# Decoder layer on eight cores: the first head prepared alone, key rotation on GpSimd, context keys and values projected in one accumulation each

## The chip, the cores and the metric

The kernel runs on the 8 cores of one Trainium2 chip. Each core computes 256 of the 2048 tokens (half of one of four sequences) and nothing passes between cores. The metric is device time in microseconds of the slowest core.

## The reference

One decoder layer with a layer norm after each of three residual steps:

```python
x = layernorm(x + mla_attention(x))        # 16 heads, queries via a 192-wide, keys/values via a 128-wide latent, rope on 64 of 128
x = layernorm(x + cross_attention(x, ctx)) # 16 heads of 32; 48 main context rows, 16 "dca" rows with weights and norm of their own
x = layernorm(x + moe(x))                  # 8 experts of 256: 6 routed (softmax gate), 2 shared
```

In the cross attention the 64 context rows (256 wide) give keys and values: rows 0 to 47 by Wk and Wv, rows 48 to 63 by Wkv_dca. Keys are centred and scaled over the 32 elements of each head, with weight and bias of their group. The context doesn't depend on x, so keys and values can be made at any time before the cross attention.

## The kernel before, in words

Every product in high precision is three products of rounded parts: a tensor is split into hi (ScalarE, a copy that rounds) and lo (GpSimd or DVE, the difference), and `three` gives hi*hi, hi*lo, lo*hi. All engines run lists of instructions in the order of the program, with semaphores between them. Three phases follow one another: `attention_phase`, `cross_phase`, experts.

`attention_phase` has a start and 16 periods, one a head.

- **Start.** Nine products on the identity (WARM_UP, L503). `turn_x`, `keep_x` and `split_x` turn x block by block (4 of 128 tokens) and split it; `project_x` (L317) gives query latent, key latent and the 64 rotated key columns of each block; `root_mean_squares` on ScalarE and `scale` on DVE norm them. The latents are turned (L331 to L339) and split (L566 to L573, L818). `turn_k` on DVE (L803 to L808) rotates the keys; TensorE turns them (L345); they are split for head 0 and, by `copy_rotated_keys`, again for head 1 of the pair. `q_project` (L360) and `k_project` (L369) work on pairs of heads; the rotation of the queries (`turn_q`, L219 to L227) needs a swap of halves, by ScalarE for pair 0 (L604), by four DMAs for the others. `seed` (L324) puts x into the two output banks Y by a product in full fp32.
- **Period n** on TensorE (`period`): turn the probabilities of head n (`turn`, L398) and score head n+1 (`scores`, L384), block by block; `output(n-2)` (L432); `values(n-1)` (L422); `q_project` in even periods or `k_project` in odd ones for the pair n//2+2; `weigh(n)` (L411), which sums the latents into bank M. ScalarE has softmax (L641), the turned probabilities' hi (L648), `split_q`, `keep_q`, `keep_k`, `keep_latent` (L656) and the weight splits `split_qk`, `split_vo`. DVE has maxima (L842), scaling (L851), and the lo parts L856, L866, L861 (`ol_lo`, its last regular step of a head). GpSimd has q_lo (L232), wvo_lo (L1004), wqk_lo (L999) and `turn_q`.
- **Context.** `turn_ctx` turns the context once. `project_ctx(0..3)` (L454, L456) stand in periods 2 to 5: for keys, then values, once with the main weights and once with the dca weights, each one bias product and two full fp32 products over all rows; ScalarE masks the first result (L676), DVE adds the masked second one (L881). Both weight blocks (1 MB each) go through the buffer `stage`, which first holds x and at last Wq (`xwq`) of the cross attention. DVE centres the keys in period 4 (L912, L914), ScalarE squares them in period 5, the root is taken by ScalarE at the end of period 14 (L705, with a load of its function table) and DVE scales them in period 15. The columns of Wq are centred by DVE in periods 6, 8, 10, 12; v_wide, vb_hi and vb_lo come in periods 13 to 15.
- The end: output(15), then the layer norm with `sd` (L771, a square root).

## Time and profile before

| | |
|---|---|
| median of 3 runs | 278.47 us (278.08 to 279.0) |
| profiled execution | 278.7 us |
| its spans, 8 cores | 273.7 to 276.9 us; core 5 is the slowest and is the one profiled |
| busy on core 5 | PE 241.6 us (87%), DVE 210.6 (76%), ACT 165.5 (60%), POOL 142.9 (52%) |
| attention phase on core 5 | to about 166 us |

PE is TensorE's matmuls and PEld its weight loads, ACT is ScalarE, POOL GpSimd, SP the queue of the DMAs. A fp32 product leaves two records in the trace. In a timeline a row is: start in us, length in us (from the first to the last of equal instructions), engine, line, operation, output<-inputs, shapes, count, and in brackets how long the engine sat idle before it and what ended that. PEclk is the granted clock of TensorE as a share of 2.4 GHz.

### The profile page before, as it was taken

Reading aid. Unit: us, or ns where it says so; the run is one execution under the profiler, and the core shown is the slowest. Engines: PE = TensorE matmul, PEld = TensorE weight load, DVE = VectorE, ACT = ScalarE, POOL = GpSimd, SP = SyncE. Lnnn points to the kernel's source line nnn. Section 1 sums busy time; section 2 is a strip of 40 time slices with the busy share of each in tenths; the row PEclk is TensorE's granted clock in tenths of the full one; section 3 lists DMA queues with packets and bytes.
Section 4 is the critical chain, followed back from the end, with each engine's and each line's share of the span. In section 5 each row is a group of like instructions: output and inputs, shape, how many; then the busy total and the mean of one; then the engine's idle time right before and its main releaser. Section 6 shows DMA issues by size and latency. Waiting matters only on the chain. (4 is left out here: it accounts for less than half of the span.)

```text
span 276.9 us, 4335 instructions; the slowest of 8 cores (273.7 to 276.9 us)
## 1 busy us (share of the span) xinstructions
PE 241.6 (87%) x1477; PEld 206.2 (74%) x1477; DVE 210.6 (76%) x404; ACT 165.5 (60%) x338; POOL 142.9 (52%) x104
## 2 busy tenths in 40 slices
PE   5594967999799989998998799998879997999992
PEld 5593556787396868896877579966769996999991
DVE  2478898977549799999997454698735999998634
ACT  2368798975464949786967663556647254442442
POOL 4224248776156493979474556643501666645420
PEclk9599799999799999999999999999999999999998
DMA  7990106506207130304000404800022645643002
GB/s 164 271 330 7 49 25 202 153 17 209 92 14 245 53 118 1 114 2 114 0 2 1 151 2 162 292 15 0 0 86 96 227 128 225 236 112 140 2 0 76
DMA packets 10226, 28.61 MB, mean 103 GB/s; under 512 B 2614, under 2 KB 4918, under 8 KB 8924
## 3 DMA queue, kind: packets, MB, share of 16 engines
q1 hardware_dynamic: 10204, 28.33, 32.0%
q8 instruction: 12, 0.20, 0.3%
q14 instruction: 10, 0.08, 0.1%
HBM read 26.89 MB, written 0.52 MB: 99 GB/s over the span
## 5 line engine op out<-in xcount | busy, mean ns | idle before, releaser
L1004 POOL TENSOR_TENSOR wvo_lo<-wvo_raw,wvo_hi 128x1280 fp32r<-128x1280 f32 x8 | 23.6, 2952 | 17.3 <-ACT wvo_hi L630 17.3
L641 ACT ACTIVATE X<-X,neg_max 128x512 f32<-128x512 f32 x32 | 21.2, 663 | 16.9 <-DVE neg_max L842 16.1
L1632 PE MATMUL GU<-xT_hi,gu_hi 128*128 128x256 f32 x112 | 28.2, 284 | 1.9 <-issue 1.9
L1632 PE MATMUL GU<-xT_hi,gu_lo 128*128 128x256 f32 x112 | 28.0, 282 | 0.0
L1516 POOL TENSOR_TENSOR gu_lo<-gu_raw,gu_hi 128x1536 fp32r<-128x1536 f32 (+1 forms) x8 | 24.9, 3117 | 5.8 <-ACT gu_hi L1506 4.6
L856 DVE TENSOR_TENSOR pT_lo<-TR,pT_hi 128x512 fp32r<-128x512 f32 x32 | 21.8, 683 | 6.3 <-ACT pT_hi L648 6.1
L1899 POOL TENSOR_TENSOR fh_lo<-h,fh_hi 128x256 fp32r<-128x256 f32 x12 | 9.3, 772 | 30.4 <-DVE fh_hi L1782 30.4
L851 DVE TENSOR_SCALAR probs<-X,inv 128x512 f32<-128x512 f32 x32 | 24.0, 751 | 1.1
L1632 PEld LDWEIGHTS GU<-xT_hi,gu_hi 128*128 128x128 f32 x112 | 21.4, 191 | 2.6 <-issue 2.3
L232 POOL TENSOR_TENSOR q_lo<-q_rot,q_hi 128x512 fp32r<-128x512 f32 x8 | 10.3, 1282 | 24.6 <-ACT q_hi L612 24.6
L842 DVE TENSOR_REDUCE neg_max<-X 128x1 f32<-128x512 f32 x32 | 21.8, 680 | 1.2 <-PE X L384 1.2
L398 PE MATMUL TR<-ident,probs 128*128 128x128 f32 x128 | 19.4, 274 | 3.3 <-DVE k_lo L830 1.3
L1632 PEld LDWEIGHTS GU<-xT_hi,gu_lo 128*128 128x128 f32 x112 | 21.4, 191 | 0.2
L1534 DVE TENSOR_TENSOR dn_lo<-dn_raw,dn_hi 128x1024 fp32r<-128x1024 f32 x8 | 20.2, 2521 | 1.0 <-ACT dn_hi L1529 0.8
L411 PE MATMUL M<-pT_hi,c_hi 128*128 128x256 f32 x64 | 18.6, 291 | 2.2 <-DVE pT_lo L856 2.2
L398 PEld LDWEIGHTS TR<-ident,probs 128*128 128x128 f32 x128 | 15.0, 140 | 6.9 <-issue 3.9
L648 ACT ACTIVATE pT_hi<-TR 128x512 fp32r<-128x512 f32 x32 | 18.2, 595 | 3.1 <-PE TR L398 2.9
L411 PE MATMUL M<-pT_lo,c_hi 128*128 128x256 f32 x64 | 18.1, 282 | 0.0
L411 PE MATMUL M<-pT_hi,c_lo 128*128 128x256 f32 x64 | 18.0, 282 | 0.0
L1632 PE MATMUL GU<-xT_lo,gu_hi 128*128 128x256 f32 x112 | 18.0, 283 | 0.0
L1727 ACT ACTIVATE silu<-GU,bias 128x256 f32<-128x256 f32 x16 | 7.6, 474 | 16.4 <-PE GU L1632 16.4
L999 POOL TENSOR_TENSOR wqk_lo<-wqk_raw,wqk_hi 128x640 fp32r<-128x640 f32 x8 | 13.0, 1624 | 7.0 <-ACT wqk_hi L637 7.0
(374 smaller groups left out, 810.3 us busy)
## 6 DMA issues: line engine op xcount, KB each, us to landing
gu_raw<-in_wgu_dram SPq DMA_DIRECT2D x6, 1024.0 KB, 6.9
wvo_raw<-in_wvo_dram SPq DMA_DIRECT2D x8, 640.0 KB, 5.5
dn_raw<-in_wdn_dram SPq DMA_DIRECT2D x6, 512.0 KB, 4.9
wqk_raw<-in_wqk_dram SPq DMA_DIRECT2D x8, 320.0 KB, 6.8
stage<-in_xwkv_dram SPq DMA_DIRECT2D x2, 1024.0 KB, 7.1
stage<-in_x_dram SPq DMA_DIRECT2D x2, 512.0 KB, 9.0
stage<-in_xwq_dram SPq DMA_DIRECT2D x1, 1024.0 KB, 6.8
stage<-in_xwo_dram SPq DMA_DIRECT2D x1, 1024.0 KB, 4.9
```

The lines of the kernel that those rows point to most:

```text
L398: mm = pe.transpose(TR[t][:, k * P:(k + 1) * P], probs[:, t, k * P:(k + 1) * P], ident[:, :])
L411: mm = pe.matmul(latent, lhsT, rhs, start=k == 0 and i == 0, stop=k == TT - 1 and i == 2)
L641: act.activation(S[t][:, :], S[t][:, :], ACT.Exp, bias=neg_max[:, n % 2, t:t + 1], scale=1.0, accum_out=total[:, n % 2, t:t + 1]).then_inc ...
L648: act.activation(pT_hi[:, :, t * P:(t + 1) * P], TR[t][:, :].rearrange("p (k q) -> p k q", k=TT), ACT.Copy).then_inc(s["pT_hi_kept"], 1)
L842: dve.tensor_reduce(neg_max[:, n % 2, t:t + 1], S[t][:, :], AX.X, ALU.max, negate=True)\
L851: dve.tensor_scalar(probs[:, t, :], S[t][:, :], inv[:, n % 2, t:t + 1], None, ALU.mult)\
L856: dve.tensor_tensor(pT_lo[:, :, t * P:(t + 1) * P], TR[t][:, :].rearrange("p (k q) -> p k q", k=TT), f32(pT_hi[:, :, t * P:(t + 1) * P]), ...
L999: pool.tensor_tensor(wqk_lo[:, j % 2, :], wqk_raw[:, j % 2, :], f32(wqk_hi[:, j % 2, :]), ALU.subtract)\
L1004: pool.tensor_tensor(wvo_lo[:, j % 2, :], wvo_raw[:, j % 2, :], f32(wvo_hi[:, j % 2, :]), ALU.subtract)\
L1516: pool.tensor_tensor(gu_lo[:, k % 2, 0:POOL_D, 0:width(k)], gu_raw[:, k % 2, 0:POOL_D, 0:width(k)], f32(gu_hi[:, k % 2, 0:POOL_D, 0:width( ...
L1534: dve.tensor_tensor(dn_lo[:, k % 2, :, :], dn_raw[:, k % 2, :, :], f32(dn_hi[:, k % 2, :, :]), ALU.subtract).then_inc(s["dn_lo"], 1)
L1632: mm = pe.matmul(GU[k % 2 * HT + a][:, u * NQ:(u + 1) * NQ], lhsT, rhs, start=i == 0, stop=i == len(steps) - 1)
```

## The change

- 27 warm-up products in place of 9.
- x is put into the banks Y from its split parts (`xT_hi`, `xT_lo`, products with a rounded identity), so `stage` comes free after x is turned; the keys' weight block is fetched into it then, the values' block into a buffer of its own (`spare`), and `xwq` after the first projection.
- `turn_k` moves from DVE to GpSimd. Queries of heads 0 and 1 are rotated and split apart: head 0 by DVE, head 1 by GpSimd (`turn_first`, `rest_of_first`); `swap_first`, `keep_rotated_keys`, `keep_k(0)` go head by head. The rotated keys reach the second buffer by four DMAs in place of `copy_rotated_keys`. The load of the table for Exp now stands after `swap_first(0)`.
- The turned context is kept twice, with the other group's columns zero. `project_ctx(0)` (keys) stands ahead of the first scores, `project_ctx(1)` (values) in period 0, each one sum of a bias product and four fp32 products in bank M; `weigh(0)` waits for both to be copied. No masks, no merging on DVE. `weigh(0)` is issued ahead of `q_project(2)`, `k_project(1)` between the blocks of period 0.
- ScalarE has `keep_k(1)`, `split_vo(0)` and `split_qk(3)` in period 0. GpSimd copies `sel`, does c_lo after `split_qk(2)`, and takes the keys' root as a power (-0.5) in period 4; DVE centres them at the end of period 1 and scales them in period 5. v_wide, vb_hi, vb_lo move to periods 12, 13, 14. Wq is centred in periods 4 to 11, sums in even, differences in odd ones. ScalarE has no square root before `sd`.

```diff
-WARM_UP = 9
+WARM_UP = 27
...
-XWQ_PERIOD = 6
+KEYS_PERIOD = 1
+XWQ_PERIOD = 4
+VALUES_PERIOD = 12
...
             sp.dma_start(tab[:, :, :, :], dram["rope_T"]).then_inc(s["tab_loaded"], 16)
+            sp.wait_ge(s["xT_done"], TT)
+            sp.dma_start(xwk, dram["xwkv"][0]).then_inc(s["xwk_loaded"], 16)
             load_vo(0)
+            load_qk(2)
+            sp.dma_start(xwv, dram["xwkv"][1]).then_inc(s["xwv_loaded"], 16)
+            load_qk(3)
             load_vo(1)
-            load_qk(2)
-            load_qk(3)
+            sp.wait_ge(s["abT_lo_kept"], 5)
+            for part in (k_hi, k_lo):
+                for e, r in ((0, NOPE), (1, 0)):
+                    sp.dma_start(f32(part[r:r + ROPE, 1, e, :]), f32(part[r:r + ROPE, 0, e, :])).then_inc(s["k_copied"], 16)
             swap(1)
-            sp.wait_ge(s["seeded"], 1)
-            sp.dma_start(xwkv, dram["xwkv"][0]).then_inc(s["stage_loaded"], 16)
+            sp.wait_ge(s["kv_done"], 1)
+            sp.dma_start(stage[:, :, :], dram["xwq"]).then_inc(s["xwq_loaded"], 16)
...
-            def seed():
-
-                for u in range(QT):
-                    mm = pe.matmul(Y[u][:, :], ident[:, :], x_in[:, u, :], start=True, stop=False)
-                mm.then_inc(s["seeded"], 1)
+            def seed(u):
+
+                if u == 0:
+                    pe.wait_ge(s["ident_made"], 3)
+                    pe.wait_ge(s["xT_lo_kept"], QT)
+                for d in range(DT):
+                    for i, part in enumerate((xT_hi, xT_lo)):
+                        pe.matmul(Y[u][:, d * P:(d + 1) * P], part[:, d, u * P:(u + 1) * P], ident_r[:, :],
+                                  start=d == i == 0, stop=False)
...
+            def project_ctx(i):
+
+
+                if i == 0:
+                    pe.wait_ge(s["ctx_kept"], 2)
+                    pe.wait_ge(s["rows_kept"], 1)
+                    pe.wait_ge(s["sel_kept"], 1)
                     pe.wait_ge(s["small_made"], 3)
-                pe.wait_ge(s["stage_loaded"], 16 * (j // 2 + 1))
-
-                if j % 2 == 0:
-                    pe.wait_ge(s["k_lo_kept"], 2 * (j // 2 + 3))
+                    pe.wait_ge(s["xwk_loaded"], 16)
                 else:
-                    pe.wait_ge(s["q_kept"], j // 2 + 4)
-                pe.matmul(QK[:, :], sel[:, QT + j, :], rows[:, :], start=True, stop=False)
-                for k in range(CT):
-                    mm = pe.matmul(QK[:, :], ctxT[:, k, :], xwkv[:, k, j % 2, :], start=False, stop=k == CT - 1)
+                    pe.wait_ge(s["kv_kept"], 1)
+                    pe.wait_ge(s["xwv_loaded"], 16)
+                pe.matmul(context_bank[:, :], sel[:, QT + i, :], rows[:, :], start=True, stop=False)
+                for g in range(2):
+                    for k in range(CT):
+                        mm = pe.matmul(context_bank[:, :], ctxT[:, g, k, :], (xwk, xwv)[i][:, k, g, :], start=False,
+                                       stop=g == 1 and k == CT - 1)
                 mm.then_inc(s["kv_done"], 1)
...
             def period(n):
                 for t in range(QT):
                     turn(n, t)
                     if n + 1 < H:
                         scores(n + 1, t)
-                if 0 <= n - 1 - KV_PERIOD < 4:
-                    project_ctx(n - 1 - KV_PERIOD)
+                    if n == t == 0:
+                        k_project(1)
+                if n == 0:
+                    project_ctx(1)
                 if n >= 2:
                     output(n - 2)
                 if n:
                     values(n - 1)
-                after_ctx(n)
+                if n == 0:
+                    pe.wait_ge(s["c_split"], 2)
+                    weigh(0)
                 if n % 2 == 0 and n // 2 + 2 < PAIRS:
                     q_project(n // 2 + 2)
                 if n % 2 == 1 and n // 2 + 2 < PAIRS:
                     k_project(n // 2 + 2)
-                weigh(n)
+                if n:
+                    weigh(n)
 
...
             turn_key_latents()
+            turn_ctx()
             pe.wait_ge(s["abT_lo_kept"], 2)
             q_project(0)
-            turn_rotated_keys()
             pe.wait_ge(s["abT_lo_kept"], 3)
             k_project(0)
-            seed()
-            turn_ctx()
-            pe.wait_ge(s["abT_lo_kept"], 5)
+            turn_rotated_keys()
+            seed(1)
+            project_ctx(0)
             for t in range(QT):
                 scores(0, t)
             q_project(1)
-            k_project(1)
-            pe.wait_ge(s["c_split"], 2)
             for n in range(H):
                 period(n)
...
+            def keep_context(i):
+
+                act.wait_ge(s["kv_done"], i + 1)
+                act.activation((k_sel, v_sel)[i][:, :], context_bank[:, :], ACT.Copy).then_inc(s["kv_kept"], 1)
 
...
+                    keep_k(1)
                 if n % 2 == 0 and j - 1 < PAIRS:
                     split_q(j - 1)
                 if n + 1 < H:
                     softmax(n + 1, 0)
-                if n in (KV_PERIOD + 1, KV_PERIOD + 3):
-
-                    i = (n - 1 - KV_PERIOD) // 2
-                    act.wait_ge(s["kv_done"], 2 * i + 1)
-                    act.activation((k_sel, v_sel)[i][:, :], QK[:, :], ACT.Copy, scale=masks[:, 0:1])\
-                       .then_inc(s["kv_masked"], 1)
+                if n == 0:
+                    split_vo(0, 0)
+                    split_vo(0, 1)
+                    keep_context(1)
+                    split_qk(3)
...
+            act.wait_ge(s["abT_done"], 3)
+            for g, keys in enumerate((slice(0, MAIN), slice(MAIN, KEYS))):
+                act.wait_ge(s["padded"], 5)
+                act.activation(ctxT[:, g, :, :].rearrange("p k (c n) -> p k c n", c=2)[:, :, :, keys],
+                               S[1][:, 0:CT * P].rearrange("p (k c n) -> p k c n", k=CT, c=2)[:, :, :, keys],
+                               ACT.Copy).then_inc(s["ctx_kept"], 1)
+            keep_first()
+            swap_first(0)
+            act.activation(warm[:, 0:1], eps_a[:, 0:1], ACT.Exp)
+            keep_rotated_keys(0)
+            keep_k(0, (0,))
+            split_first(0)
+            swap_first(1)
+            keep_rotated_keys(1)
+            keep_k(0, (1,))
+            softmax(0, 0)
+            split_first(1)
+            softmax(0, 1)
+            keep_q(1)
+            keep_context(0)
+            split_qk(2)
             act.wait_ge(s["scaled"], QT + TT)
             act.activation(c_hi[:, :, :], qc[:, :, QR:QR + KVR], ACT.Copy).then_inc(s["c_split"], 1)
...
+                    dve.wait_ge(s["kv_parts"], 1)
+                    dve.tensor_reduce(k_var[:, 0, :], heads_of(k_sq), AX.X, ALU.add).then_inc(s["k_scaled"], 1)
+                if n == KEYS_PERIOD + 4:
+                    dve.wait_ge(s["k_scaled"], 4)
+                    dve.tensor_tensor(heads_of(k_sel[:, :]), heads_of(k_sel[:, :]),
+                                      k_var[:, 1, :].unsqueeze(2).to_broadcast([P, XH, HD]), ALU.mult)\
+                       .then_inc(s["k_scaled"], 1)
+                if n == 2:
+                    make_small()
                 c, odd = divmod(n - XWQ_PERIOD, 2)
                 if 0 <= c < DT and not odd:
-                    dve.wait_ge(s["stage_loaded"], 48)
+                    dve.wait_ge(s["xwq_loaded"], 16)
+                    sum_heads(heads_of(stage[:, c, :]), mean[:, 0:XH], s["centred"])
+                if 0 <= c < DT and odd:
                     less_means(heads_of(stage[:, c, :]), mean[:, 0:XH], s["centred"], 4 + 2 * c)
...
-            split_latents((0, 1))
-            turn_k()
-            split_latents((2,))
-            turn_q(dve, 0)
-            split_rotated_keys()
-            split_k(0)
+            split_latents((0, 1, 2))
+            turn_first(dve, 0)
+            split_rotated_keys(0)
+            split_k(0, (0,))
+            rest_of_first(dve, 0)
+            split_rotated_keys(1)
             row_max(0, 0)
+            split_k(0, (1,))
             row_max(0, 1)
             normalise(0, 0)
...
+
+                pool.wait_ge(s["pe_kept"], TT)
+                k1, k2 = qc[:, :, QR + KVR:QR + KVR + HALF], qc[:, :, QR + KVR + HALF:AW]
+                for j, (k, c) in enumerate(((k1, 0), (k2, 1), (k1, 1), (k2, 0))):
+                    pool.tensor_tensor(ktmp[:, j, :, :], k, ktab[:, :, c, :], ALU.mult).then_inc(s["k_rot"], 1)
+                pool.wait_ge(s["k_rot"], 4)
+                for c in range(2):
+                    o = c * ROPE
+                    pool.tensor_tensor(kpe[:, :, o:o + HALF], ktmp[:, 0, :, :], ktmp[:, 1, :, :], ALU.subtract)
+                    pool.tensor_tensor(kpe[:, :, o + HALF:o + ROPE], ktmp[:, 2, :, :], ktmp[:, 3, :, :], ALU.add)\
+                       .then_inc(s["k_rot"], 1)
+
             pool.memset(ident[:, :], 0.0).then_inc(s["ident_made"], 1)
             pool.wait_ge(s["ident_made"], 1)
...
             split_qk(0)
+            split_qk(1)
+            pool.wait_ge(s["context_loaded"], 80)
+            pool.tensor_copy(sel[:, :, :], sel_raw[:, :, :]).then_inc(s["sel_kept"], 1)
+            turn_k()
+            turn_first(pool, 1)
+            rest_of_first(pool, 1)
+            split_qk(2)
             pool.wait_ge(s["c_split"], 1)
             pool.tensor_tensor(c_lo[:, :, :], qc[:, :, QR:QR + KVR], f32(c_hi[:, :, :]), ALU.subtract)\
                 .then_inc(s["c_split"], 1)
-            split_qk(1)
-            take_rest_of_q(pool, 0)
-            split_qk(2)
...
-                    pool.wait_ge(s["kv_joined"], 2)
+                if n == KEYS_PERIOD + 3:
+                    pool.wait_ge(s["k_scaled"], 1)
+                    pool.memset(k_var[:, 2, :], -0.5).then_inc(s["k_scaled"], 1)
+                    pool.tensor_scalar(k_var[:, 1, :], k_var[:, 0, :], X_EPS, None, ALU.add).then_inc(s["k_scaled"], 1)
+                    pool.wait_ge(s["k_scaled"], 3)
+                    pool.tensor_tensor(k_var[:, 1, :], k_var[:, 1, :], k_var[:, 2, :], ALU.pow)\
+                        .then_inc(s["k_scaled"], 1)
...
```

## Rows read from the trace of the kernel before

**Rows 1.** Span of a core: us, mean granted TensorE clock.

```profile
core 6: 276.5 us, clock 0.972
```

**Rows 2.** Stretches of core 5: length, busy PE, PEld, DVE, ACT, POOL; clock; DMA; GB/s.

```profile
53.40:69.40 16.00, 16.00 (x91) 12.81 (x90) 12.25 (x23) 10.98 (x25) 9.81 (x7) 1.00 0.39 125
69.40:90.50 21.10, 18.57 (x92) 13.82 (x91) 14.40 (x27) 11.29 (x24) 9.97 (x6) 0.92 0.36 121
90.50:106.30 15.80, 14.42 (x91) 12.13 (x90) 14.15 (x26) 11.64 (x26) 10.00 (x6) 1.00 0.20 64
106.30:119.40 13.10, 12.95 (x84) 11.36 (x83) 12.54 (x24) 10.93 (x25) 10.46 (x7) 1.00 0.21 62
119.40:133.50 14.10, 13.31 (x85) 11.41 (x84) 13.54 (x26) 10.51 (x25) 10.12 (x7) 1.00 0.20 56
133.50:144.80 11.30, 10.29 (x63) 8.69 (x62) 11.09 (x23) 8.16 (x20) 8.26 (x4) 1.00 0.01 1
```

**Rows 3.** Timeline of TensorE, core 5, context projections of heads 2 and 4.

```profile
62.41 1.88 PE L456 MATMUL QK<-stage,ctxT 128*128 128x512 f32 x4
72.27 0.51 PE L454 MATMUL QK<-rows,sel 128*128 128x512 f32 x1 [1.85 <-DMA stage<-in_xwkv_dram]
```

**Rows 4.** Timeline of DVE, core 6, ol_lo of heads 3 and 5.

```profile
70.03 0.48 DVE L861 SCALAR_TENSOR_TENSOR ol_lo<-M,norm_w,ol_hi 128x256 fp32r<-128x256 f32 x1
88.58 0.48 DVE L861 SCALAR_TENSOR_TENSOR ol_lo<-M,norm_w,ol_hi 128x256 fp32r<-128x256 f32 x1
```

**Rows 5.** Timeline of DVE and TensorE, core 5, the start.

```profile
25.76 1.62 DVE L807 TENSOR_TENSOR kpe<-ktmp 128x128 f32<-128x128 f32 x1
37.57 1.23 DVE L952 TENSOR_TENSOR rows<-rows_raw,rows 6x512 fp32r<-6x512 f32 x1
...
23.34 0.38 PE L360 MATMUL QK<-qaT_hi,wqk_hi 128*128 128x256 f32 x1 [0.24 <-DVE qaT_hi L818]
27.63 0.66 PE L345 MATMUL TR<-ident,kpe 128*128 128x128 f32 x4 [2.84 <-DVE kpe L808]
33.23 0.47 PE L384 MATMUL X<-k_hi,q_hi 128*128 128x512 f32 x1 [0.38 <-issue]
```

**Rows 6.** Warm-up (timeline), then clock by stretch, core 5; columns as rows 2.

```profile
1.52 3.80 PE L503 MATMUL X<-ident 128*128 128x128 f32 x18 [1.52 <-POOL ident L1009]
...
14.00:15.00 1.00, 1.00 (x5) 1.00 (x4) 0.84 (x5) 0.77 (x2) 0.15 (x1) 0.50 1.09 175
74.00:75.00 1.00, 1.00 (x4) 0.48 (x2) 0.00 (x0) 0.00 (x0) 0.00 (x0) 0.50 0.06 16
```

**Rows 7.** Timeline of GpSimd, core 5, start and head 0.

```profile
33.98 1.57 POOL L999 TENSOR_TENSOR wqk_lo<-wqk_raw,wqk_hi 128x640 fp32r<-128x640 f32 x1 [0.85 <-ACT wqk_hi L637]
42.09 1.29 POOL L227 TENSOR_TENSOR q_rot<-q_cos,q_swap 128x512 f32<-128x512 f32 x1
```

**Rows 8.** Timeline of ScalarE, core 5, the start.

```profile
24.98 1.28 ACT L744 ACT_TABLE_LOAD   x1
26.28 0.20 ACT L744 ACTIVATE warm<-eps_a 128x1 f32<-128x1 f32 x1
27.05 1.74 ACT L604 ACTIVATE q_swap<-q_raw 32x256 f32<-32x256 f32 x4
29.92 1.20 ACT L621 ACTIVATE k_hi<-QK 64x512 fp32r<-64x512 f32 x2
```

**Rows 9.** Timeline of DVE, core 5, heads 0 to 7.

```profile
46.95 0.48 DVE L861 SCALAR_TENSOR_TENSOR ol_lo<-M,norm_w,ol_hi 128x256 fp32r<-128x256 f32 x1
98.67 1.80 DVE L914 SCALAR_TENSOR_TENSOR stage<-mean,stage 128x512 f32<-128x512 f32 x1
...
112.79 0.86 DVE L914 SCALAR_TENSOR_TENSOR stage<-mean,stage 128x512 f32<-128x512 f32 x1
```

**Rows 10.** Timeline of DVE and ScalarE, core 5, heads 14, 15 and the norm.

```profile
154.05 1.29 DVE L856 TENSOR_TENSOR pT_lo<-TR,pT_hi 128x512 fp32r<-128x512 f32 x2 [2.60 <-ACT pT_hi L648]
...
162.64 0.30 ACT L771 ACTIVATE sd<-mv,eps_a 128x1 f32<-128x1 f32 x1 [0.42 <-DVE mv L978]
```

More of the change, by code:

```diff
@@ L1049, in _ @@
                         .then_inc(kept["spread"], 1)
[L1050 to L1056 removed]
+                if n == VALUES_PERIOD + 2:
+                    pool.wait_ge(s["kv_parts"], 2)
+                    pool.wait_ge(kept["spread"], 1)
+                    pool.tensor_tensor(vb_lo[:, :, :, :], v_wide[:, :, :, :], f32(vb_hi[:, :, :, :]), ALU.subtract)\
+                        .then_inc(kept["spread"], 1)
+            for part, done, n, to in ((kT_hi, "kv_parts", 4, kept["kb_hi"]), (kT_lo, "k_scaled", 6, kept["kb_lo"])):
                 pool.wait_ge(s[done], n)
```

344 lines of the change are left out of this document (163 added, 181 removed).

## The prediction

> **What bounds the kernel now.** The spans of all cores come first. Core 5, profiled, is the slowest with 276.9 us, and the program took 278.7, 1.8 us around it; core 6 stands 0.4 behind [rows 1]. The chain of work that ended last only reaches back to 203.8 us, so it says nothing of the stage that is changed; there the busy time by stretch, a pair of heads a row, cut at the last DVE step of a head (ol_lo, L861), is the view to read [rows 2]. Length and the two busy columns, TensorE and DVE, are what counts. Heads 8 and 9 (106.3 to 119.4) are undisturbed: 13.1 us, TensorE busy 12.95 of them, DVE 12.5. That pair is the floor: TensorE sets it, and DVE has little room. Against it heads 2 and 3 take 16.0 us, heads 4 and 5 21.1 us. What lies between is the context projection: one fp32 product is two records of 0.47 us, 0.93 us here and 0.85 in steady flow [rows 3], two of them and a bias product make about 2 us in each of four periods. In head 4 TensorE first waited 1.85 us for the second weight block, whose buffer came free late, and its clock then was at 0.50 [rows 3, 6]. Core 6 took 18.5 us from ol_lo(3) to ol_lo(5) [rows 4], core 5 21.1, so 2.5 us of it are core 5's own. I price heads 4 and 5 by core 6.
>
> Ahead of the heads the start is a serial relay: TensorE projects x at clock 0.50 to 15 us [rows 6] and starts the query product at 23.34; DVE turns the keys until 27.5, one 128x128 operation of it taking 1.62 us while GpSimd is busy; TensorE waits 2.84 us for the turned keys; the first scores come at 33.23 [rows 5].
>
> **The sum, part by part.**
>
> *Warm-up, 27 products.* Nine took 3.80 us in 18 records [rows 6], 0.21 each. 54 come to 11.4 us at that rate and end at 13.0, after x has landed (its turning starts at 9.83); if the clock rises on the way, as it rose during the work that ended its low stretch at 15 us, to some 7.5, and end at 9.0. I take this. The low clock covered 9.8 to 15.0; at the high one the same work takes 2.6 us, and the splits of x on ScalarE and DVE set the pace instead. project_x ends at 18.7 (21.07 before): 2.4 us gained, none if the clock stays low, 1 lost if the warm-up ends at 13.0.
>
> *First head alone.* scale(3) now stands behind the row split of 1.23 us [rows 5] and ends at 20.35. The query product: 21.35 to 22.5. GpSimd turns the keys in eight 128x128 operations; a 128x512 one costs 1.29 there [rows 7], so 0.35 each with its start and 2.8 in all, from 20.0 to 23.0, beside the query product and costing nothing. ScalarE then has one chain with no gap: copy q 0.5, two swaps 0.87 (four were 1.74), table load 1.3 (hidden before, now on the path), rotated keys 0.6, keys 0.6, q_hi 0.35 [rows 8]: 27.0. q_lo on DVE: scores at 27.8, 5.4 us before their old place. The first context projection (a bias product of 0.23 and 4 x 0.85: 3.6 us) runs 24.1 to 27.7 on TensorE, under this chain, and just fits; were TensorE late, each us of it counts. The keys' weights are asked for at 12 us and some 1.0 MB lies in the queue ahead; about 18.5 is when they land, no wait.
>
> *Head 0.* Here the gain meets a new queue. Softmax of head 0 on ScalarE ends at 31.9, keep_q(1) 32.4, keep_context(0) 33.0, split_qk(2) 33.7. GpSimd's queue is fixed: wqk_lo(2) 1.57 waits for that, then c_lo 1.27 (128x512 too), then turn_q(1), 3 x 1.29 [rows 7]: q_rot at 40.4 (43.4 before). ScalarE's split_q(1) waits for it; queued behind it are softmax(1,0), both wvo_hi halves (1.35), and keep_context(1). TensorE has finished the value projection at 38.3, but weigh(0) writes the same bank and waits for keep_context(1). So ScalarE: 41.0, 41.9, 43.15, 43.7, and weigh(0) at 43.75 (44.69 before). TensorE has been idle 5.5 us by then; after its idle time between the warm-up and 9.83, and after the wait that ended at 72.3, its clock was at half [rows 3, 6]. At half speed weigh(0) and q_project(2) take 4.3 us in place of 2.6, keep_q(2) and keep_latent(0) follow, and ol_lo(0) starts at 49.2 where it was 46.95 [rows 9]: **2.2 us later**. With the clock kept, 0.5 later. Bounds: 5.4 earlier (all that the first scores gain, no new queue) to 4 later (half speed into head 1).
>
> *Heads 1 to 13.* The four half projections leave TensorE in heads 2 to 5 (7.7 us). Floor of a pair 13.1. DVE's 12.5 us in heads 8 and 9 hold one means-and-subtract of the xwq rows (0.68 + 0.86), so its own sum is 11.0. Beside it: the two merges go, the small constants (0.6) come to head 2, the k_sel centring to head 1, and the xwq means are taken after even heads and subtracted after odd ones, where GpSimd idles: the subtraction took 0.86 so and 1.80 beside GpSimd [rows 9]. Pairs then: heads 2 and 3 13.6 (16.0: -2.4); 4 and 5 13.1 (core 6: 18.5: -5.4); 6 and 7 13.6 (15.8: -2.2); 8 and 9 the same; 10 and 11 13.1 (14.1: -0.9); 12 and 13 10.9 (11.3: -0.4). Together **-11.3**. GpSimd gets pow and two small operations in head 4, on 16 elements; no row shows pow. Nearest rows: 0.20 for a tiny operation on ScalarE [rows 8], 1.29 for 512 elements on GpSimd [rows 7], the engine in question. I take 1 us, by the second, hidden in GpSimd's idle 3.4 us a pair; it can't gain. v_wide and vb move to heads 12 to 14, where GpSimd idles.
>
> *Heads 14 and 15.* ScalarE's vb_hi and table load leave head 14; DVE waited 2.60 us for pT_hi behind them [rows 10]. What is late next is TensorE's turning of probs (15,1), at 151.1: **-2.6**. DVE's k_sel scaling leaves too, but lay beside weigh(15): nothing.
>
> *What comes back.* With the square root gone from head 14, the next one is sd (L771), in the layer norm, where every engine waits. Its table load now falls just ahead of sd at 162.64, before which ScalarE idled 0.42 [rows 10]. From load to next operation is 1.3 us [rows 8]: 0.9 if it runs ahead of the wait, 1.3 if it stands behind. I take **+1.0**. The rows put the whole switch at 1.3 us. The Trainium skill (ScalarE: Activation LUTs, What ACT_TABLE_LOAD costs) puts a switch at about 2.66 us, a drain of 1.38 after the load; by it this term were 2.4 and the sum 1.4 us worse. After the load at 24.98 the next operation came 1.30 us later, and this decides [rows 8].
>
> *Nothing:* the seeds from the split x run between waits; the swap's DMAs stand behind four key copies on SP's queue (4 x 0.6 us), ended by 31.5, before q_kept(1) at 32.4; the later stages hold no edit but shift.
>
> Sum on core 6 as the typical core: +2.2 - 11.3 - 2.6 + 1.0 = -10.7; 276.5 - 10.7 = 265.8, with 1.8 around it 267.6. The median of the runs is 0.2 below the profiled one: **267.4 us**.
>
> **The rivals.**
> A. *The start keeps its gain.* ScalarE gets q_rot earlier, or the idle of TensorE is short. For: the first scores are 5 us ahead. Against: GpSimd's queue, whose order and durations are known. ol_lo(0) 2 to 3 us earlier than before: 267.4 - 4.7 = 262.7.
> B. *The pair floor isn't reached.* DVE has 13.2 us of work in heads 2 and 3 and 6 and 7; ScalarE and GpSimd hold each other up as after head 5. Each of six pairs 0.7 longer: 267.4 + 4.2 = 271.6.
> C. *It doesn't do what it says: the warm-up fails.* Low clock until 15 us or later, or products still running when x lands (13.0): start 2.4 to 5 later, 270 to 272.
> D. *Half speed in the heads: slower.* The place is TensorE after the idle in head 0. At half clock a pair costs 13 us more. Gain is used up once the low clock has cost 11 us, 22 us of dense work at half speed, nearly two pairs. 290 if it lasts three pairs. Against: after both dips clock 1.00 was back within 3.5 to 5.2 us of work [rows 3, 6]. The Trainium skill (TensorE: Matmul & The Clock Gate, What's actually happening) has the engine at 1.2 GHz after idling and at 2.4 GHz once busy again; the trace agrees (0.50, 1.00), which speaks against D lasting.
>
> **How the numbers follow.** Forecast (264.5 to 269.5) 0.45; A 0.22; B 0.13; C 0.08; no net change, from several losses together, 0.05; D 0.07. The range takes forecast, A, most of B and C: 261.5 to 272. A measurement tells about 0.3% (0.8 us). Faster 0.88, same 0.04, slower 0.08.
>
> **What will show it.** Right: clock 1.00 from 10 to 20 us; first scores near 27.8; q_rot(1) near 40.4, with ScalarE idle ahead of q_hi for 3 to 4 us and TensorE idle some 5 us ahead of weigh(0); ol_lo(0) near 49, ol_lo(5) some 40 later; pairs of 13 to 13.6 us; a table load just ahead of sd and none in head 14. Wrong: GpSimd's pow over 3 us, DVE waiting for k_scaled; clock under 1.00 in heads 1 to 3; a wait for the weights xwk ahead of the first scores.

## The result and the profile after

The changed kernel takes **269.74 us** (median of 4 runs, 269.55 to 271.92) beside 278.74 (278.08 to 279.19) for the kernel before on the same chip: a ratio of 0.970, 95% interval 0.966 to 0.974. That is 9.0 us less; the forecast was 267.4, 11.1 less. The result lies 0.2 us above the band of 264.5 to 269.5 that the main forecast had, and within the whole range of 261.5 to 272. In later experiments some runs had part of their cores at a lower clock through much of the span: such runs are left out of the times below, so that experiments 6, 8 and 12 give none, and of their traces only the other cores, called undisturbed, are compared.

The profiled execution took 269.55 us. Its spans by core, of which three lines stand here (the other five are 264.7 to 267.5):

```profile
core 0: 267.8 us, clock 0.974
core 2: 264.7 us, clock 0.989
core 6: 267.4 us, clock 0.977
```

The clock already says something: cores at 0.99 are 2 to 3 us shorter than those at 0.975. The pairs of heads on core 0, with the columns of [rows 2]: heads 2 and 3, 4 and 5, 6 and 7, and 12 and 13, each cut at the ol_lo of its last head (the two pairs between, left out here, take 13.2 and 13.1 us):

```profile
57.00:70.70 13.70, 12.94 (x84) 11.36 (x83) 13.41 (x26) 11.04 (x25) 9.55 (x6) 1.00 0.33 113
70.70:83.20 12.50, 12.50 (x84) 11.07 (x82) 12.26 (x25) 10.33 (x24) 9.55 (x7) 1.00 0.28 92
83.20:98.00 14.80, 13.35 (x87) 11.55 (x85) 14.21 (x26) 11.00 (x25) 13.63 (x10) 1.00 0.19 54
...
124.30:135.30 11.00, 10.55 (x68) 9.21 (x67) 10.41 (x22) 8.19 (x20) 8.27 (x5) 1.00 0.00 0
```

The two pairs that held the context projection fell from 16.0 and 18.6 us to 13.7 and 12.5 (core 6 in both kernels). One pair stands out: heads 6 and 7, 14.8, with GpSimd busy 13.63 of them. The start, timeline of TensorE on core 0 (start, duration, line, output and inputs; in brackets the idle time before and its releaser): the warm-up, the last product of project_x, the first scores.

```profile
1.52 7.90 PE L550 MATMUL X<-ident 128*128 128x128 f32 x54 [1.52 <-POOL ident L1062]
...
19.32 0.28 PE L350 MATMUL TR<-xwq_hi,wvo_lo 128*128 128x192 f32 x1
...
28.93 0.80 PE L429 MATMUL X<-k_hi,q_hi 128*128 128x512 f32 x1
```

Head 0, the timelines of GpSimd, ScalarE, TensorE and DVE on core 0:

```profile
40.18 1.26 POOL L237 TENSOR_TENSOR q_rot<-q_cos,q_swap 128x512 f32<-128x512 f32 x1
...
41.47 0.63 ACT L665 ACTIVATE q_hi<-q_rot 128x512 fp32r<-128x512 f32 x1 [3.87 <-POOL q_rot L237]
42.80 1.35 ACT L688 ACTIVATE wvo_hi<-wvo_raw 128x640 fp32r<-128x640 f32 x2
44.05 0.58 ACT L680 ACTIVATE rows_raw<-M 128x512 f32<-128x512 f32 x1
...
36.64 3.59 PE L503 MATMUL M<-spare,ctxT 128*128 128x512 f32 x8
44.78 0.55 PE L457 MATMUL M<-pT_hi,c_hi 128*128 128x256 f32 x1 [4.55 <-ACT rows_raw L680]
45.13 0.41 PE L457 MATMUL M<-pT_lo,c_hi 128*128 128x256 f32 x1
45.34 0.41 PE L457 MATMUL M<-pT_hi,c_lo 128*128 128x256 f32 x1
...
50.67 0.48 DVE L898 SCALAR_TENSOR_TENSOR ol_lo<-M,norm_w,ol_hi 128x256 fp32r<-128x256 f32 x1 [3.75 <-ACT ol_hi L714]
```

This is the queue that the prediction named. TensorE ended the value projection at 40.2 and waited 4.55 us for the copy rows_raw, which stood on ScalarE behind q_hi, itself held for 3.87 us by GpSimd's q_rot. Afterwards the products of weigh(0), from the second on, start 0.21 us apart, where 0.12 is the spacing at the high clock (experiment 2); the stretch 44.8 to 49.2 shows clock 0.50.

Where the 9.1 us of core 6 went (276.5 [rows 1] to 267.4), cut at its ol_lo rows:

```
stretch of core 6         before    after   change   forecast
start to ol_lo(0)          47.5      50.8     +3.3      +2.2
ol_lo(0) to ol_lo(13)      95.3      84.6    -10.7     -11.3
ol_lo(13) to ol_lo(15)     12.8      11.1     -1.7      -2.6
ol_lo(15) to the end      120.9     120.9      0.0      +1.0
sum                       276.5     267.4     -9.1     -10.7
```

### The profile page after: what moved, and what is told of

Read it like the earlier page. It is cut to its first block and busy times, and to the rows that moved or that the text cites. A ratio compares the mean times of both kernels' runs of the same rounds, so it can differ in the third digit from the quotient of the medians.

```text
span 267.8 us, 4431 instructions; the slowest of 8 cores (264.7 to 267.8 us)
## 1 busy us (share of the span) xinstructions
PE 241.5 (90%) x1523; PEld 210.7 (79%) x1523; DVE 202.3 (76%) x392; ACT 161.9 (60%) x336; POOL 151.9 (57%) x120
## 5 line engine op out<-in xcount | busy, mean ns | idle before, releaser
L1696 PE MATMUL GU<-xT_hi,gu_hi 128*128 128x256 f32 x112 | 29.2, 292 | 2.1 <-issue 2.1
L1696 PE MATMUL GU<-xT_hi,gu_lo 128*128 128x256 f32 x112 | 28.9, 289 | 0.0
L699 ACT ACTIVATE X<-X,neg_max 128x512 f32<-128x512 f32 x32 | 21.1, 660 | 12.8 <-DVE neg_max L879 12.5
L1696 PEld LDWEIGHTS GU<-xT_hi,gu_hi 128*128 128x128 f32 x112 | 22.2, 198 | 2.8 <-issue 2.5
L1696 PEld LDWEIGHTS GU<-xT_hi,gu_lo 128*128 128x128 f32 x112 | 22.2, 199 | 0.2
L1598 DVE TENSOR_TENSOR dn_lo<-dn_raw,dn_hi 128x1024 fp32r<-128x1024 f32 x8 | 18.2, 2270 | 1.8 <-ACT dn_hi L1593 1.6
L457 PE MATMUL M<-pT_hi,c_lo 128*128 128x256 f32 x64 | 18.6, 291 | 0.0
L457 PE MATMUL M<-pT_lo,c_hi 128*128 128x256 f32 x64 | 18.6, 291 | 0.0
L1696 PE MATMUL GU<-xT_lo,gu_hi 128*128 128x256 f32 x112 | 18.4, 287 | 0.0
L457 PEld LDWEIGHTS M<-pT_hi,c_hi 128*128 128x128 f32 x64 | 12.7, 198 | 7.0 <-issue 5.3
L1570 ACT ACTIVATE gu_hi<-gu_raw 128x1024 fp32r<-128x1024 f32 (+1 forms) x8 | 11.9, 1481 | 8.4 <-DMA gu_raw<-in_wgu_dram 8.4
```

Of the source, the lines that this page charges most:

```text
L457: mm = pe.matmul(latent, lhsT, rhs, start=k == 0 and i == 0, stop=k == TT - 1 and i == 2)
L699: act.activation(S[t][:, :], S[t][:, :], ACT.Exp, bias=neg_max[:, n % 2, t:t + 1], scale=1.0, accum_out=total[:, n % 2, t:t + 1]).then_inc ...
L1570: op = act.activation(gu_hi[:, k % 2, rows, 0:width(k)], gu_raw[:, k % 2, rows, 0:width(k)], ACT.Copy)
L1598: dve.tensor_tensor(dn_lo[:, k % 2, :, :], dn_raw[:, k % 2, :, :], f32(dn_hi[:, k % 2, :, :]), ALU.subtract).then_inc(s["dn_lo"], 1)
L1696: mm = pe.matmul(GU[k % 2 * HT + a][:, u * NQ:(u + 1) * NQ], lhsT, rhs, start=i == 0, stop=i == len(steps) - 1)
```

## The experiments

The kernel before was run beside experiments 1 to 4 on their chip and took 278.8 us there, as above, so their times can be set beside 269.74. The medians over the eight cores for the changed kernel, for comparison below: project_x's last product at 19.0 us (20.7 in the kernel before), first scores 28.7 (33.1), ol_lo(0) 50.2 (47.1), and x1, the first normed output on DVE (the row spare<-Y,mv,rs in experiment 6), 152.7 (162.0). Behind x1 both kernels take 112.9 us on a core that keeps the high clock in the expert stage, and up to 1.9 more on one that doesn't (experiment 5), so what is gained in the heads is best read at x1.

### 1. The value projection's copy first

On ScalarE in head 0:

```diff
                 if n == 0:
                     keep_k(1)
+                    keep_context(1)
...
                     split_vo(0, 1)
-                    keep_context(1)
```

> The changed kernel with one copy moved: on ScalarE in head 0 keep_context(1) stands right behind keep_k(1), ahead of split_q(1). Theory (the order on ScalarE holds weigh(0)): the value projection ends near 40.4, its copy runs at 40.4 to 41.0 in ScalarE's idle 3.87 us ahead of q_hi, and weigh(0) starts near 41.1 where it was 44.78. TensorE's wait falls from 4.55 to under 1 us; if the low clock comes from that wait, weigh(0) and q_project(2) run at the high clock (2.6 us in place of 4.7) and end near 43.8. ol_lo(0) then waits for keep_q(2), which stands behind softmax(1,1) on ScalarE: near 46.5 in place of 50.67, 4 us earlier. What is late next is GpSimd's q_rot, q_lo and wvo_lo, unchanged (wvo_lo ends at 47.1), needed by values(0) only in head 1: so 2.5 to 4 of the 4 us reach the end, 266 to 267 us. Rival 1 (GpSimd's queue sets the place anyway): ol_lo(0) earlier, but ol_lo(1) and ol_lo(2) where they were; under 1 us in all, 269. Rival 2 (the dip comes whatever TensorE waits): clock 0.5 in the rows of weigh(0) still, ol_lo(0) near 48.5, 267.5 us.

267.77 us, 2.0 less than the changed kernel, where the theory had 266 to 267; median ol_lo(0) 47.7, 2.5 earlier, and x1 2.6 earlier. Core 0, ScalarE and TensorE:

```profile
39.39 0.60 ACT L680 ACTIVATE rows_raw<-M 128x512 f32<-128x512 f32 x1 [2.68 <-PE M L503]
...
40.13 0.35 PE L457 MATMUL M<-pT_hi,c_hi 128*128 128x256 f32 x1 [0.78 <-ACT rows_raw L680]
44.33 0.36 PE L399 MATMUL QK<-qaT_hi,wqk_hi 128*128 128x256 f32 x1 [2.53 <-DVE k_lo L874]
```

weigh(0) comes 4.6 us earlier (0.9 of it because the first scores of this core did), and behind it a second wait of 2.5 us shows, for k_lo: DVE had split_k(1) behind normalise(1, 0), which waits for the softmax behind q_rot. On three of eight cores the clock still fell there (ol_lo(0) 48.5 to 48.8), on five not (46.8 to 48.0). The order on ScalarE held weigh(0); GpSimd's queue didn't take its place.

### 2. The wait filled with products

Ahead of weigh(0) on TensorE:

```diff
+                    pe.wait_ge(s["pT_lo_kept"], QT)
+                    for _ in range(17):
+                        pe.matmul(TR[1][:, :], cT_hi[:, 0:P], cT_hi[:, :], start=True, stop=True)
```

> The changed kernel with 17 products of 512 columns (0.235 us each at the high clock, 4.0 us) added on TensorE between the value projection and weigh(0), written to the free bank TR[1] and read by nobody. Nothing else moves: weigh(0) still waits for keep_context(1), which comes at 44.6. Theory (the low clock comes from the idle TensorE, and is a price of its own): records of weigh(0) are 0.12 us apart where they were 0.21, weigh(0) and q_project(2) take 2.6 in place of 4.7 us, ol_lo(0) stands near 48.6 (50.67 before), 2 us earlier, and 1.5 to 2 of it reach the end: 267.7 to 268.2. Rival (the clock falls for another reason, or the rate is set by something else): spacing 0.21 again, ol_lo(0) at 50.7, 269.7. Second rival (the products run late themselves, and hold weigh(0)): weigh(0) after 45.0.

267.09 us (266.95 to 267.52, 3 runs); ol_lo(0) at 48.4 in the median, 1.8 earlier, x1 1.9 earlier, and no core with a clock under 1.00 in the place. The rest of the 2.6 us lies behind x1, where only two cores show the low clock in the expert stage and five did in the changed kernel. TensorE, core 0:

```profile
39.09 4.44 PE L540 MATMUL TR<-cT_hi 128*128 128x512 f32 x17
44.24 0.36 PE L457 MATMUL M<-pT_hi,c_hi 128*128 128x256 f32 x1 [0.71 <-ACT rows_raw L683]
44.44 0.28 PE L457 MATMUL M<-pT_lo,c_hi 128*128 128x256 f32 x1
44.55 0.28 PE L457 MATMUL M<-pT_hi,c_lo 128*128 128x256 f32 x1
```

weigh(0) waits for the same copy as before, but from the second on its products are 0.12 us apart. So the low clock is a price of its own, 1.8 us at ol_lo(0), beside the wait.

### 3 and 4. The warm-up alone

> The changed kernel with WARM_UP = 9 as before, all else changed. Theory: the low clock comes back over the turning and the projection of x; project_x ends near 21.1 to 21.5 (19.6 with 27), first scores near 30.7 (28.93), and 1.5 to 2.4 us of it reach the end: 271.3 to 272. Rival 1 (what follows is held by GpSimd's queue, which starts at softmax(0)): as much, since that queue waits for ScalarE's chain too; so a smaller loss at the end, under 0.8 us, would mean another wait on the way that is not bound to the projection (for instance the landing of the second half of x, or split x). Rival 2 (warm-up does nothing): project_x ends at 19.6, no change.

> The kernel before with WARM_UP = 27 alone. Theory: the low clock of 9.8 to 15 us goes; project_x ends near 19.0 (21.07 before on core 5), the first scores come 1.5 to 2.4 us earlier than 33.23, and the same 1.5 to 2.4 us reach the end of the program: 276.3 to 277.0 (278.5 before). Rival (DVE's chain of key rotation, which runs until 27.5, and GpSimd's order absorb it): under 0.7 us, 278.

With 9 the changed kernel's project_x ends at 20.7 in the median and the first scores come at 30.3: 1.7 and 1.6 us later; the median span is 1.2 longer, the time 272.6 (272.0 to 273.5), 2.9 more and over the 271.3 to 272 expected: the slowest core, 0 with 270.9, kept the low clock until just ahead of its ol_lo(0) at 52.8, and its head 2 then took 7.2 us in place of 6.4. With 27 the kernel before has 19.1 and 31.6, 1.6 and 1.5 earlier; its time, 278.0 (275.5 to 279.6, ratio 0.995, interval 0.988 to 1.001), doesn't resolve a gain. The term is 1.6 us, not 2.4. What takes the rest is not isolated; the trace shows TensorE of the changed kernel waiting 0.67 and 0.42 us for the transfers while it turns x (core 0).

### 5. The wait in the expert stage filled

TensorE waits 1.9 us ahead of gate_up(3, 0) in both kernels. In the changed one the products behind it run at the low clock on five of eight cores, as on core 0:

```profile
219.93 0.53 PE L1696 MATMUL GU<-xT_hi,gu_hi 128*128 128x256 f32 x1 [2.12 <-issue]
220.25 0.42 PE L1696 MATMUL GU<-xT_hi,gu_lo 128*128 128x256 f32 x1
220.47 0.41 PE L1696 MATMUL GU<-xT_hi,gu_hi 128*128 128x256 f32 x1
```

```diff
             def gate_up(k, a):
+                if k == 3 and a == 0:
+                    pe.wait_ge(s["silu_done"], HT * (k - 2) + a + 1)
+                    pe.wait_ge(s["h_done"], HT * (k - 2) + a + 1)
+                    for _ in range(14):
+                        pe.matmul(GU[k % 2 * HT + a][:, 0:NQ], xT_hi[:, 0, 0:P], xT_hi[:, 0, :], start=True, stop=True)
```

> The changed kernel with 14 products of 256 columns (0.12 us each, 1.7 us) added on TensorE ahead of gate_up(3, 0) in the expert stage, in the 1.9 us in which it waits there in both kernels; result read by nobody. Theory (the low clock of 218 to 223 us on five of eight cores after that wait costs each some 1.7 us): no core shows a clock under 1.00 between 215 and 225, all spans lie within 1 us of the shortest ones, 264.7 to 265.7, and the slowest core falls by 1.5 to 2: 267.5 to 268.2 us. Rival (the low clock is a matter of the chip and comes all the same): 0.5 at 218 on some cores, 269.5. Second rival (the products end behind the wait): gate_up(3,0) starts up to 0.3 us later.

None of the six undisturbed cores shows a low clock there; their spans are 264.6 to 266.7, a little wider than the 264.7 to 265.7 expected. Core 0:

```profile
217.22 1.82 PE L1688 MATMUL GU<-xT_hi 128*128 128x256 f32 x14
219.31 0.36 PE L1701 MATMUL GU<-xT_hi,gu_hi 128*128 128x256 f32 x1 [0.27 <-issue]
219.51 0.28 PE L1701 MATMUL GU<-xT_hi,gu_lo 128*128 128x256 f32 x1
```

From x1 to the end the changed kernel takes 112.9 us on the cores without the low clock and 114.4 to 114.8 on those with it: 1.5 to 1.9 us. The one run with all cores undisturbed took 268.41. That products in the wait keep the clock up is shown; what it is worth on the slowest core is read in the ninth.

### 6. The table load in head 15

In the changed kernel the load stands in the norm; ScalarE, then DVE, core 0:

```profile
150.55 1.28 ACT L827 ACT_TABLE_LOAD   x1
151.85 0.30 ACT L827 ACTIVATE sd<-mv,eps_a 128x1 f32<-128x1 f32 x1
...
150.03 0.70 DVE L1012 BATCH_NORM_STATS2 bn<-Y 128x6 f32<-128x512 f32 x1 [1.05 <-PE Y L478]
152.98 0.81 DVE L1025 TENSOR_SCALAR spare<-Y,mv,rs 128x512 f32<-128x512 f32 x1
```

```diff
                 keep_turned(n, 1)
+                if n == H - 1:
+                    act.activation(warm[:, 0:1], eps_a[:, 0:1], ACT.Sqrt)
```

> The changed kernel with one square root of a constant on ScalarE in head 15, behind keep_turned(15,1), so that the table load of 1.28 us falls at 143.4 to 144.6, where ScalarE idled 1.15 us. Theory (the load just ahead of sd holds the layer norm): from the first bn_stats to the x1 product 2.28 us as in the kernel before in place of 2.95, so 0.67 earlier, at most 0.3 given back because o_hi(14) comes at 144.9 in place of 144.5: net 0.4 to 0.7 us, 269.0 to 269.3. Rival (TensorE's LN_FILL products or bn_aggr set the place as well): bn to x1 2.9 still, no change. Where my forecast put +1.0 on this, a measured 0.67 sizes the term.

From bn_stats to x1 it takes 2.28 us on every core, as in the kernel before, where the changed one has 2.95; ol_lo(15) to x1 falls from 6.5 to 5.9, and head 15 isn't longer. The 269.0 to 269.3 expected for the whole is not tested. ScalarE, core 0:

```profile
142.64 1.28 ACT L727 ACT_TABLE_LOAD   x1
143.94 0.20 ACT L727 ACTIVATE warm<-eps_a 128x1 f32<-128x1 f32 x1
...
150.24 0.29 ACT L829 ACTIVATE sd<-mv,eps_a 128x1 f32<-128x1 f32 x1 [0.44 <-DVE mv L1020]
```

### 7. pow behind the query's rotation

The changed kernel around ol_lo(5) at 83.2 us, core 0: GpSimd, ScalarE, DVE, TensorE.

```profile
79.75 2.94 POOL L1104 TENSOR_TENSOR k_var<-k_var 128x16 f32<-128x16 f32 x1
85.72 1.60 POOL L237 TENSOR_TENSOR q_rot<-q_cos,q_swap 128x512 f32<-128x512 f32 x1
...
87.36 0.63 ACT L665 ACTIVATE q_hi<-q_rot 128x512 fp32r<-128x512 f32 x1 [2.72 <-POOL q_rot L237]
...
83.56 0.94 DVE L932 TENSOR_TENSOR k_sel<-k_sel,k_var 128x512 f32<-128x512 f32 x1
84.42 1.77 DVE L961 SCALAR_TENSOR_TENSOR stage<-mean,stage 128x512 f32<-128x512 f32 x1
...
86.94 0.36 PE L468 MATMUL TR<-ol_hi,wvo_hi 128*128 128x256 f32 x1 [1.45 <-DVE pT_lo L893]
```

Two things are late at once: ScalarE waits 2.72 us for q_rot, behind pow, and TensorE waits 1.45 us for pT_lo, which on DVE stands behind the scaling of k_sel and the subtraction.

The edit moves GpSimd's block from head 4 to behind turn_q(4) in head 5 (`if n == KEYS_PERIOD + 3` to `+ 4`) and DVE's k_sel scaling one head on (`+ 4` to `+ 5`).

> The changed kernel with GpSimd's pow (2.94 us) moved from ahead of turn_q(4) in head 4 to behind it in head 5, and DVE's scaling of k_sel (0.94) from the end of head 5 to the end of head 6. Theory (pow holds turn_q(4), so that q_hi(4) on ScalarE comes 2.7 us late and pair 6/7 takes 14.84 us): q_rot(4) ends near 84.5 in place of 87.3, the stage subtraction of 1.77 us no longer stands behind the k_sel scaling, pair 6/7 takes 13.4 to 13.7 us, 1.2 us less, and ol_lo(7) and all that follow are 1.0 to 1.3 us earlier: 268.5 us. Rival 1 (the pair is longer because of the two DVE steps at the end of head 5, and the scaling now costs the same in head 6): under 0.4 us. Rival 2 (pow behind q_rot holds q_lo(4) and wvo_lo): pair 6/7 14 or more, with TensorE waiting for q_lo or wvo_lo in head 7.

Only half came. Head 6 became 2 us shorter (ol_lo(5) to ol_lo(6) 5.9 us, 8.0 in the changed kernel), but heads 6 and 7 together still took 15.0 (median; 14.8 in the changed kernel), and the pair behind became 0.7 shorter; the one run with all cores undisturbed took 269.4, with 268.5 expected. Rival 2's reason doesn't hold, as TensorE waited for no q_lo or wvo_lo. Rival 1's comes nearer: the cost of the scaling went with it, and grew. GpSimd, then DVE, core 0:

```profile
84.11 3.42 POOL L1104 TENSOR_TENSOR k_var<-k_var 128x16 f32<-128x16 f32 x1
88.76 2.94 POOL L1044 TENSOR_TENSOR wvo_lo<-wvo_raw,wvo_hi 128x1280 fp32r<-128x1280 f32 x1
...
89.93 2.33 DVE L932 TENSOR_TENSOR k_sel<-k_sel,k_var 128x512 f32<-128x512 f32 x1
```

The scaling took 2.33 us in its new place beside GpSimd's wvo_lo, where it had taken 0.94, and TensorE then waited for pT_lo. Moving a DVE step moved the collision with it. As pow and the scaling moved together, here and in experiment 9, their shares are not separated.

### 8. The keys first on DVE, too

To the first experiment's kernel, on DVE in head 0:

```diff
+                if n == 0:
+                    split_k(1)
                 if n + 1 < H:
                     normalise(n + 1, 0)
-                if n == 0:
-                    split_k(1)
```

> The first experiment's kernel (keep_context(1) ahead of split_q(1)) and beside it split_k(1) ahead of normalise(1,0) on DVE in head 0. There TensorE waited 2.53 us for k_lo between weigh(0) and q_project(2). Theory (DVE's order is the second wait in the place): split_k(1) runs in DVE's idle time at 37.5 to 39, q_project(2) follows weigh(0) without a gap, keep_q(2) then stands only behind softmax(1,1) (ends 44.4), ol_lo(0) near 45.5 where the first experiment had 46.8 to 47.4 on the cores without low clock: 1.2 to 1.5 us earlier on those, up to 3 on the ones with it. End 1.3 to 2 us earlier than the first experiment: 265.5 to 266.5. Rival (GpSimd's queue is next: wvo_lo ends 46.1 and wqk_lo and q_cos follow; turn_q(2) and scores of head 4 late): ol_lo(0) earlier but ol_lo(2) where it was, no change from the first experiment.

ol_lo(0) at 46.0 in the median (45.3 to 46.4), 4.2 earlier than in the changed kernel, and x1 as much earlier on the cores undisturbed up to there (148.4 in their median, with 152.7): nothing between takes it back. No core has a low clock in head 0. The 265.5 to 266.5 expected for the whole is not tested. TensorE and DVE, core 0:

```profile
41.18 0.35 PE L457 MATMUL M<-pT_hi,c_hi 128*128 128x256 f32 x1 [0.78 <-ACT rows_raw L680]
42.68 0.28 PE L399 MATMUL QK<-qaT_hi,wqk_hi 128*128 128x256 f32 x1
...
46.40 0.47 DVE L898 SCALAR_TENSOR_TENSOR ol_lo<-M,norm_w,ol_hi 128x256 fp32r<-128x256 f32 x1
```

### 9 and 10. All together, beside the changed kernel

The edits of 5, 6 and 8, and pow at the end of GpSimd's head 11 with the k_sel scaling at the end of DVE's head 13, where GpSimd should be idle.

> The changed kernel with five edits: keep_context(1) first on ScalarE and split_k(1) first on DVE in head 0 (the eighth experiment), the table load in head 15 (the sixth), the 14 products ahead of gate_up(3, 0) (the fifth), and pow moved to the end of head 11 on GpSimd with DVE's k_sel scaling at the end of head 13, where GpSimd is idle at 135 to 140 us and DVE waited 1.57 us. Theory, terms from the traces: head 0 -4.1, norm -0.65, pair 6/7 13.4 to 13.7 in place of 14.84, so -1.2, with q_rot(4) near 2.7 us earlier and the stage subtraction about 1 us shorter; pow in head 11 costs GpSimd 3.3 us against 2.4 us of idle, so pair 12/13 at most 0.5 longer; low clock at 218 gone, -1.5 on the slowest core. Spans 259 to 261.5, time 262.5 to 263.5. The k_sel scaling takes 0.94 us there. Rival (pow costs the same wherever it stands): pair 6/7 13.5 but pair 12/13 12.2 in place of 10.98, 264.0 or more.

> The changed kernel as it is, beside the combined one on the same chip: 269.5 to 270, low clock in head 0 on all cores, low clock at 218 us on some cores and not on others.

**260.99 us** (260.85 to 261.68, 5 runs) beside 269.56 (269.44 to 269.72, 4 runs) on the same chip: 8.6 us faster than the changed kernel, by 3.2%, and 1.5 better than the 262.5 to 263.5 expected, mostly in heads 6 to 9. Core 0, heads 6 and 7, 8 and 9, and 12 and 13, columns as in [rows 2]:

```profile
78.70:91.50 12.80, 12.80 (x87) 11.58 (x85) 12.34 (x25) 11.11 (x25) 9.89 (x7) 1.00 0.27 76
91.50:104.40 12.90, 12.90 (x86) 11.42 (x84) 12.66 (x24) 10.96 (x25) 10.57 (x8) 1.00 0.19 60
...
117.50:128.90 11.40, 10.85 (x68) 9.23 (x67) 10.59 (x22) 8.15 (x20) 11.23 (x8) 1.00 0.00 0
```

Heads 6 and 7 take 12.8 in place of 14.8, heads 8 and 9 12.9 in place of 13.2, and heads 12 and 13 0.4 more. Two DVE steps that had been stretched are short here, with GpSimd idle beside the first and nearly so beside the second:

```profile
79.12 0.68 DVE L963 SCALAR_TENSOR_TENSOR stage<-mean,stage 128x512 f32<-128x512 f32 x1
...
129.29 0.79 DVE L934 TENSOR_TENSOR k_sel<-k_sel,k_var 128x512 f32<-128x512 f32 x1
```

To x1 the gain is 7.0 us (medians 152.6 and 145.6); the rest of the 8.6 is the low clock in the expert stage, which four of the eight cores of the tenth run show at 220 us (spans 267.3 to 267.9; 264.5 to 265.6 without) and none of the ninth (258.1 to 259.9). These five edits were run together; apart from head 0, the norm and the expert stage their single shares are read from the trace.

### 11. The keys turned on DVE

turn_k back on DVE, between the splits of the query and key latents.

> The changed kernel with the rotation of the keys back on DVE (turn_k between split_latents of the query latents and of the keys' latents, as in the kernel before). Theory: eight operations, 1 to 2.2 us on DVE by the kernel before, stand ahead of split_latents(2), turn_first(0) and the first keys; the first scores come 1.5 to 2 us later (30.4 to 31) and most of it reaches head 0: 271 to 271.7. Rival (ScalarE's chain of copies, swaps, table load and keys sets q_hi(0), not DVE): first scores at 28.9 to 29.3, no difference over 0.4 us. My prediction let GpSimd's keys cost nothing, and priced no gain for them by themselves.

270.48 us (270.30 to 270.84) beside 269.56: 0.9 more. First scores 29.4 in the median, 0.7 later, and x1 0.8 later. The move to GpSimd is worth 0.9 us, about half of what the theory had and over the rival's 0.4. The prediction had only asked what it costs there.

### 12. The kernel before without its context products

The 16 fp32 products left out, the bias product kept.

> The kernel before with the sixteen fp32 products of the context projection left out in heads 2 to 5 (only the bias products stay, so the context's keys and values are not computed). Theory (the projection on TensorE is what lengthens those pairs): each period loses 1.8 us, pair 2/3 goes from 16.0 to 14.0 at most 14.4 (DVE's merges and key centring stay), pair 4/5 from 18.5 to 14 or 15, with the wait for the second weight block and the low clock at 72 gone; in all -5.5 to -7.5, 271 to 273. Pairs 6/7 stay at 15.8 and 10/11 at 14.1. Rival (DVE's merges and centring are the longer chain in those pairs): under 4 us in all, pair 2/3 over 15.

On core 2, undisturbed, heads 2 and 3 take 14.1 us and heads 4 and 5 16.5, where the kernel before had 16.1 and 18.4 on core 2 (ol_lo rows); the span is 269.4, 274.0 before. So the products are worth 2.0 and 1.9 there, between the theory and the rival. The second pair is not down at the 14 or 15 of the theory. Core 6, the other one with little time at a lower clock, has 14.0 and 18.3 (16.0 and 18.6 before): there TensorE's clock fell to 0.50 behind the wait for v_sel shown below, so the 1.9 rests on one core. Heads 4 and 5 of core 2, DVE and TensorE:

```profile
75.31 1.40 DVE L912 SCALAR_TENSOR_TENSOR k_sel<-mean,k_sel 128x512 f32<-128x512 f32 x1
...
79.82 0.50 PE L369 MATMUL QK<-cT_hi,wqk_hi 128*128 128x512 f32 x1 [1.77 <-DVE v_sel L879]
```

The changed kernel has 12.5 there. For the other 4 us the trace points to the merge (v_sel, for which TensorE waited 1.77 us on the bank QK) and to the centring of k_sel ahead of DVE's next head: DVE works without a gap from ol_lo(4) to ol_lo(5), 9.0 us, and 2.8 of its steps there are the means, the centring and the merge. No run leaves these out, so this share is argued and not shown.

## Why the prediction was right, and where it missed

**The main step held.** Heads 1 to 13 gave 10.7 us of the forecast 11.3. Two errors within it partly cancel: heads 4 and 5 came 0.6 below the forecast, heads 6 and 7 1.3 above. The cause was read too simply: the prediction put what lay above the floor in heads 2 to 5 on the projection in TensorE. On core 2 these pairs gained 8.3 us, and experiment 12 gives the products 3.9 of them; the trace points to the merges and the centring for most of the rest, which the prediction counted but priced in no pair. That the two pairs still came out near the forecast is in part luck. And the floor of 13.1 us was no floor: heads 4 and 5, which hold one sum of the xwq rows and no subtraction, take 12.5, and heads 6 and 7 took 12.8 in the ninth experiment. No run takes the split of the first head, the seeds from the split x or the new places of the Wq steps back alone.

**The 2.3 us between forecast and result.** On core 6, whose terms were added up, 1.6 us are missing (table above). 0.4 more come from core 0, now the slowest, and 0.4 from the median, which lies 0.2 above the profiled run and was taken 0.2 below it (all rounded).

**pow was mis-sized and misplaced.** Taken at 1 us in "GpSimd's idle 3.4 us a pair", it took 2.94 us for 16 elements, and the idle time isn't one block: what stood behind it was turn_q(4). The prediction had named pow over 3 us as a sign of being wrong; 2.94 lies just short of it. Heads 6 and 7 came to 14.9 (core 6) where 13.6 was forecast: 1.3 us, and experiment 9 gets 2.0 back. Part of it is DVE's: the scaling and the subtraction took 2.6 us ahead of pT_lo, and the subtraction alone 1.77 where the prediction expected 0.86 with GpSimd idle.

**Warm-up.** Forecast 2.4 us, measured 1.6 (experiments 3 and 4); the products ended at 9.4 where 9.0 was forecast. Rival C fell: the clock is 1.00 from 9 to 20 us. First scores came at 28.9 on core 0 (28.7 in the median) with 27.8 forecast; project_x, which ended at 19.6 there with 18.7 forecast, accounts for 0.9 of it. The keys' rotation on GpSimd, for which the sum had no term of its own, is worth 0.9 us of the result (experiment 11).

**Head 0.** q_rot ended at 41.4 where 40.4 was forecast, as late as the first scores; the wait was 4.55 us where 5.5 was forecast, and the half speed came as forecast. ol_lo(0) lay 3.3 us later than in the kernel before (core 6) with 2.2 forecast: the late start carried through. Experiments 1, 2 and 8 show each link: copy order, clock, keys' order. Rival A fell; with two lines moved, in experiment 8, ol_lo(0) comes 1.1 us ahead of the kernel before (medians), where A had 2 to 3. The Trainium skill (TensorE: Matmul & The Clock Gate, What's actually happening) has the engine at half clock after idling and at full clock under work; experiment 2 agrees, as filling the wait alone keeps it at 1.00.

**Heads 14 and 15** gave 1.7 of 2.6: the wait of 2.60 us [rows 10] went, but vb_hi now stands in head 13 and DVE waits 1.57 us for pT_hi there. The step that failed is "what is late next".

**The table load** cost 0.67 us on the path, forecast 1.0. It ran ahead of the wait, as the 0.9 case had it, and part lay beside bn_aggr. From ol_lo(15) to x1 it is nearly gone, since ol_lo(15) to bn_stats fell from 4.07 us (core 5) to 3.57 (core 0): DVE's wait there for the split of the turned keys is 0.74 us, with 1.25 before, which fits the keys being scaled long ahead now. The Trainium skill (ScalarE: Activation LUTs, What ACT_TABLE_LOAD costs) would have given 2.4; the next operation came 1.30 us after the load's start again, and the measurement decides.

**Not in the prediction at all:** the clock of the expert stage, where the two kernels do the same work. The wait of 1.9 us is there in both kernels; after it the clock fell on one core of eight before and on five after. The slowest cores have it, and it costs them 1.5 to 1.9 us. Core 5, the slowest before, didn't have it, and core 0, the slowest after, does: up to x1 the cores gain 9.4 us in the median, and the program gains 9.0. Core 6, on which the prediction was added up, has it in both kernels, so the table above doesn't show it. That products in the wait prevent it is shown. How many cores meet it differs from run to run (six of eight in experiment 1, two in experiment 2, four in the tenth run), and why is open.

**Rivals B and D:** B named ScalarE and GpSimd holding each other up, which happened in one pair of six. D's half speed covered 4.4 us of work in head 0, not pairs.
